# Query and key splits moved from VectorE to GpSimd, with a third buffer, in a chain of transformer blocks on one core

**Profiler page.** One profiled execution on the slowest core, in us unless ns is written; L12 is line 12 of the kernel. 1 busy time (PEld: TensorE's weight loads), 2 busy tenths in 40 slices (PEclk: granted clock), 3 DMA queues, 4 the chain that ended last, 5 costly groups with the idle time before them and its releaser, 6 DMA issues.

```text
span 398.6 us, 9595 instructions
## 1 busy us (share of the span) xinstructions
PE 355.0 (89%) x3246; PEld 210.8 (53%) x3246; DVE 324.3 (81%) x898; ACT 265.1 (67%) x594; POOL 140.8 (35%) x243
## 2 busy tenths in 40 slices
PE   6999999999999889977797867999889899989994
PEld 5775454545444478866286633444344344447664
DVE  6778989998996377895569585899999997579995
ACT  3446888888878567755507755778767787765751
POOL 8633754475100033342004323447555221280001
PEclk9999999999999999996999997899999999999999
DMA  7442332223420000002000203220321200000003
GB/s 221 126 106 67 82 103 75 72 51 102 130 86 2 2 0 3 0 16 66 0 2 21 62 2 102 59 62 22 82 61 28 75 2 4 2 0 2 0 2 105
DMA packets 35829, 19.99 MB, mean 50 GB/s; under 512 B 4150, under 2 KB 34790, under 8 KB 35782
## 3 DMA queue, kind: packets, MB, share of 16 engines
q1 hardware_dynamic: 34982, 17.81, 16.8%
q10 hardware_dynamic: 608, 1.18, 0.8%
q0 software_dynamic: 192, 0.39, 0.4%
HBM read 5.58 MB, written 1.05 MB: 17 GB/s over the span
## 4 chain that ended last, share of the span: by engine, by line
PE 55%; DVE 22%; issue 7%; ACT 6%; POOL 5%; DMA 3%; SPq 2%; ACTq 0%; POOLq 0%; DVEq 0%
PE pv_ps L1367 11%; PE s_ps L1321 10%; DVE negmax_sb L938 8%; PE s_ps L1424 4%; PE out_ps L1479 3%; PE s_ps L1447 3%; PE s_ps L1655 3%; PE s_ps L1330 3%; PE prep_ps L1277 2%; ACT probT_sb L643 2%; PE s_ps L1507 2%; DVE xn_sb L922 2%; SPq L462 2%; PE out_ps L1398 2%; PE prep_ps L1281 2%
## 5 line engine op out<-in xcount | busy, mean ns | idle before, releaser
L938 DVE TENSOR_REDUCE negmax_sb<-s_ps 128x2 bf16<-128x512 f32 x256 | 163.3, 688 | 25.1 <-PE s_ps L1330 24.8
L643 ACT ACTIVATE probT_sb<-s_ps 128x512 f32<-128x512 f32 x256 | 142.3, 596 | 35.0 <-PE s_ps L1321 32.5
L1321 PE MATMUL s_ps<-stack_sb 63*128 63x256 bf16 x512 | 90.2, 275 | 11.2 <-DVE negmax_sb L938 3.7
L1330 PE MATMUL s_ps<-stack_sb 62*128 62x256 bf16 x512 | 87.3, 275 | 1.9 <-DVE negmax_sb L938 1.4
L1367 PE MATMUL pv_ps<-probT_sb,v_aug_sb 128*32 128x256 f32 x1024 | 69.9, 391 | 0.5 <-ACT probT_sb L643 0.5
L1321 PEld LDWEIGHTS s_ps<-stack_sb 63*128 63x128 bf16 x512 | 31.0, 94 | 68.5 <-ACT probT_sb L643 41.9
L503 POOL TENSOR_SCALAR rstd_sb<-mv_sb 128x2 f32<-128x2 f32 x32 | 7.1, 222 | 118.0 <-DVE mv_sb L914 117.9
L1367 PEld LDWEIGHTS pv_ps<-probT_sb,v_aug_sb 128*32 128x32 f32 x1024 | 27.0, 110 | 25.8 <-issue 13.2
L1330 PEld LDWEIGHTS s_ps<-stack_sb 62*128 62x128 bf16 x512 | 29.6, 94 | 7.3 <-DVE negmax_sb L938 3.2
L665 ACT ACTIVATE qkf_sb<-prep_ps,b_qkv_sb 128x256 f32<-128x256 f32 x56 | 23.9, 470 | 11.9 <-PE prep_ps L1281 10.3
L1189 DVE SCALAR_TENSOR_TENSOR late_sb<-late_sb,level_sb,k_inv_sb 8x256 f32<-8x256 f32 x49 | 23.2, 474 | 1.8
(11 more groups left out here) (207 smaller groups left out, 647.2 us busy)
## 6 DMA issues: line engine op xcount, KB each, us to landing
stack_sb<-parts_sb SPq DMA_DIRECT2D x186, 64.0 KB, 2.1
x_all_sb<-x SPq DMA_DIRECT2D x4, 256.0 KB, 3.0
ctxT_sb<-ctxT ACTq DMA_DIRECT2D x2, 512.0 KB, 6.3
f_w_sb<-f_w SPq DMA_DIRECT2D x2, 512.0 KB, 3.7
out<-x_all_sb SPq DMA_DIRECT2D x4, 256.0 KB, 2.4
d_w_sb<-d_w SPq DMA_DIRECT2D x2, 320.0 KB, 3.6
w_att_sb<-w_att SPq DMA_DIRECT2D x2, 256.0 KB, 4.0
stack_sb<-maxrow_sb ACTq DMA_DIRECT2D x32, 4.0 KB
```

What stands on the lines that cost most here:

```text
L643: act.activation(probT[:, c % 8], s2_ps[c % 2][:, :, :], ACT.Exp, scale=DH ** -0.5).then_inc(exp_ready, 1)
L938: dve.tensor_reduce(negmax[:, n % 2, :, max_column(max_head(h))], first_bank(c)[:, :, :], axis=AX.X, op=ALU.max, negate=True).then_inc(max ...
L1321: i = pe.matmul(s2_ps[c % 2][:, k, :], stack[rows, s3, 1, h // 2, k * P:(k + 1) * P], stack[rows, s3, 0, h // 2, :], start=True, stop=True)
L1330: i = pe.matmul(first_bank(c)[:, k, :], stack[rows, s3, 0, hp, k * P:(k + 1) * P], stack[rows, s3, 1, hp, :], start=True, stop=True)
```

**Timings so far.**

| what | value |
|---|---|
| median of 3 runs | 403.68 us (401.4 to 405.24) |
| profiled execution, its own time | 400.37 us |
| its span, mean granted clock of TensorE | 398.6 us, 0.983 |
| busy: TensorE, VectorE, ScalarE, GpSimd | 355.0, 324.3, 265.1, 140.8 us |
| first attention, 0 to 140 us: TensorE, VectorE, GpSimd busy | 130.14, 114.42, 59.05 us |
| middle stage, 140 to 225 us: TensorE, VectorE, GpSimd busy | 73.81, 63.15, 24.98 us |
| 225 to 250 us: TensorE, VectorE busy, granted clock | 18.16, 17.44 us, 0.89 |
| 300 to 325 us: TensorE, VectorE, GpSimd busy | 23.07, 24.86, 9.26 us |

**Computes.**

```python
x = x + attn0(layernorm(x))                # 16 heads of 8
x = x + cross0(layernorm(x), ctx)          # one head of 128
x = x + experts(layernorm(x))              # gelu MLP on the first 512 tokens, 128 -> 1024 -> 128
x = x + attn1(layernorm(x))                # one head of 128, causal
x = x + cross1(layernorm(x), ctx, ctx)     # 16 heads of 8: the last attention
x = x + routed_ffn(layernorm(x))           # light MLP for all, heavy MLP for 128 of 256 tokens
```

**Change tried.**

- `qkf` gets a third buffer, used by the items of the last attention that are prepared in the middle stage; the wait for a free buffer follows the buffer's last user.
- The three splits that VectorE made for the last attention go to GpSimd: two into its loop of the middle stage, behind the rstd and value bias of the item three places on, one after that loop.
- The scaled rows `xr` of the last loop all go from VectorE to GpSimd, ahead of its split of the step.
- In the last loop the layer norm statistics are taken at head 10 of the step before (of the first one at head 1 as before), rstd for the next item stands ahead of GpSimd's split, and the normalised rows, their transpose and copy and the projection and its copy come one to two heads later.

```diff
-        qkf = sb("qkf", [P, 2, 2, S])
+        qkf = sb("qkf", [P, 3, 2, S])
...
+        def slot(n):
+            return 2 if WORK[n][0] == LAST and n < MID_END else n % 2
+        def before(n):
+            return max((j for j in range(n) if slot(j) == slot(n)), default=None)
...
         def split(eng, m):
-            n, u, w = m, m % 2, item(m) % 2
+            n, u, w = m, m % 2, slot(item(m))
...
-            def xr_late(b):
+            def xr_apply(b):
                 pool.wait_ge(rn_ready, b + 1)
-                pool.wait_ge(xrT_psum, b - 1)
+                if b >= 2:
+                    pool.wait_ge(xrT_psum, b - 1)
...
                         if layer(n - 2) == CAUSAL:
                             value_bias(n - 2)
+                        if layer(n - 3) == LAST:
+                            split(pool, many(n - 3))
                     value_bias(LAST_ITEM)
+                    split(pool, B + 2)
...
-                    elif 2 <= n < B or n >= B + AHEAD_C:
+                    elif 2 <= n < B or n == B + AHEAD_C:
                         rstd_step_(item(n))
                     add_bias(n)
                     if lo == B and n >= lo + 5:
                         z_norms(n - lo - 5)
+                    if lo == B and lo + AHEAD_C <= n < lo + B - 1:
+                        rstd_step_(item(n + 1))
+                    if lo == B and n >= lo + 5:
+                        xr_apply(n - lo - 5)
+                    if n not in FIRST:
+                        split(pool, n)
                     if lo == B and n == lo + 5:
                         heavy_bias_parts()
-                    if n not in FIRST:
-                        split(pool, n)
...
             for b in range(3, B):
                 z_norms(b)
-                if b >= B - 2:
-                    xr_late(b)
+                xr_apply(b)
...
             def qk_copy(n):
                 act.wait_ge(qk_psum, n + 1)
-                if n >= 2:
-                    if IS_MID[n - 2]:
-                        act.wait_ge(sc_psum, mid(n - 2) + 1)
+                j = before(n)
+                if j is not None:
+                    if IS_MID[j]:
+                        act.wait_ge(sc_psum, mid(j) + 1)
                     else:
-                        act.wait_ge(parts_ready, many(n - 2) + 1)
+                        act.wait_ge(parts_ready, many(j) + 1)
...
-                        if h == 3 and x is not None:
+                        if h == at(lo, 3, 5) and x is not None:
                             xnT_copy(x)
...
-                        if h == 7 and x is not None:
+                        if h == at(lo, 7, 8) and x is not None:
                             qk_copy(x)
...
-            def xr_apply(b):
-                dve.wait_ge(rn_ready, b + 1)
...
-                        if layer(i) == LAST and i != MID_END - 1:
-                            split(dve, many(i))
...
-                        if h == at(lo, 0, 1) and ln is not None and ln != 1:
+                        if lo == B and h == 10 and prepared(i + 1, lo):
+                            ln_stats(prepared(i + 1, lo))
+                        if (lo == 0 and h == 0 or (i, h) == (B, 1)) and ln is not None and ln != 1:
                             ln_stats(ln)
...
-                        if (i, h) == (B, 6):
-                            split(dve, B + 2)
-                        if h == 2 and ln is not None and ln != 1:
+                        if h == at(lo, 2, 3) and ln is not None and ln != 1:
                             ln_apply(ln)
...
-                            if h == 12:
-                                xr_apply(i - 2 - B)
...
-                        if h == 4 and x is not None:
+                        if lo == 0 and h == 4 and x is not None:
                             if prep_free:
                                 pe.wait_ge(*prep_free)
                             xn_transpose(x)
                             prep_free = (xnT_ready, x + 1)
                         if h % G == 1 and h >= G and has(i, lo):
                             weighted_sum(i, h // G - 1)
-                        if h == 7 and x is not None:
+                        if lo == B and h == 5 and x is not None:
+                            if prep_free:
+                                pe.wait_ge(*prep_free)
+                            xn_transpose(x)
+                            prep_free = (xnT_ready, x + 1)
+                        if h == at(lo, 7, 8) and x is not None:
                             qk_project(x)
```

More of the change, by code:

```diff
@@ L664, in qk_copy @@
                 for a in range(1 if layer(n) == CROSS else 2):
-                    act.activation(qkf[:, n % 2, a, :], prep_ps[:, a, :], ACT.Identity,
+                    act.activation(qkf[:, slot(n), a, :], prep_ps[:, a, :], ACT.Identity,
                                    bias=b_qkv[:, layer(n), a:a + 1]).then_inc(qk_ready, 2 if layer(n) == CROSS else 1)
```

**After the run.** Run time went down by 1.3%.

The kernel takes 398.53 us (median of 4 runs, 396.42 to 401.02) against 403.72 us before (4 runs, 401.4 to 405.24): the ratio is 0.9868, with a 95% interval of 0.9829 to 0.9907. That is 5.2 us less, 1.3% by the ratio; 10.2 us were forecast. The profiled execution after took 398.36 us, its span is 396.6 us and its mean granted clock 0.991.

A forecast was written before the change was run, and what follows sets the result against it. VectorE was taken to set the pace in the last attention. Savings of 4.5 + 5.7 + 0.7 + 0.5 = 11.4 us gave 403.7 to 392.3; with 1 us put back, 393.5 us was stated, range 388 to 400.5.

The forecast's parts named there:

- the forecast's mechanism: Entry into the last attention: GpSimd's split would end near 231, 7 us earlier, and TensorE's 2.5 us stack wait goes.
- the forecast counted 4.5 us: Entry into the last attention: 4.5 us counted of 5, from the 2.5 us stack wait and a 2.5 us VectorE block.
- what leaves VectorE there shortens the step: Last attention, 275 to 300 us: VectorE, busy 23.73 of 25.00 us, sets the pace, so removing its work saves time.
- 5.7 us for the scaled rows: Steps after the entry: scaled rows leaving VectorE save 1.5 us in each of three steps, 0.4 in three others.
- 0.7 us for rstd: Steps after the entry: statistics and rstd ahead of the split remove an estimated 0.7 us of waits for GpSimd.
- as long as TensorE does not become the limit first: Last attention: condition under which work leaving VectorE shortens the step; no size given.
- The late stacks in these steps: Five steps preparing a stack: GpSimd's longer chain delays each some 2 us, giving 405 us; chance of slower 0.07.
- The middle stage was forecast to gain 0.5 us net: Middle stage: two splits leave VectorE ahead of the normalised rows (4.4 us wait), against a later stack; 0.5 us net.
- the late stack: Expert stage: GpSimd's first split ends about 3.5 us later than VectorE's did, and the stack comes as much later.
- The 1 us put back for waits at the projection bank: Shared projection bank: its users move closer together, so 1 us is added for new waits.
- the stated range: Whole kernel: 388 to 400.5 us; chance of faster by over 1% 0.80, within 1% 0.13, slower 0.07.
- the 6.4 us counted for the steps: Steps after the entry: the 5.7 us for scaled rows and 0.7 us for waits for GpSimd, taken together.

**Why the prediction was right in direction and half in size.**

The main cause of the measured gain of 5.2 us is the entry into the last attention (from the first row maxima of the last loop to the normalisation of its second step), and there the forecast's mechanism held. The split of the third prepared item stood on VectorE at the seventh head of the loop's first step and ended 11.4 us after its input was written; GpSimd, free at that moment, ends it 4.3 us after. The 2.5 us wait of TensorE for the stack is gone. The entry fell from 24.39 to 18.96 us; the forecast counted 4.5 us, 5.4 were measured in these two executions. Part of that is the clock, which the forecast did not price, and so partly luck: 2.7 of the 5.4 us are TensorE's busy time, 18.23 before and 15.57 us after for about the same work. Before, TensorE's granted clock fell to 0.50 (1.2 GHz) in this stretch ahead of that wait and again behind it, after the change it stayed at 1.00 (2.4 GHz). In four other kernels with the same code in the entry the clock did fall; three took 21.2 us for it, 3.2 us less than before, and one 19.65 us.

The entry's split carries about two thirds of the gain by itself. With it alone moved, the kernel before took 400.22 us, 0.9913 of before (0.9868 with the whole change). But GpSimd then came late with rstd, TensorE waited 2.8 us for the normalised rows, ran at half clock for 6 us, and the entry took 23.10 us. With the statistics, the normalised rows and the projection at their later heads as well, the wait was 1.2 us, the entry 21.21 us and the kernel 399.48 us. Its ratio, 0.9916, is the same as without them, so the traces show the later heads at work in the entry, and the times of the whole kernel do not show a gain by them.

The step of the prediction that failed is its first: "what leaves VectorE there shortens the step", said of the full steps of the last loop. It was read from a busy share, 23.73 of 25 us. It gave the terms of 5.7 us for the scaled rows and 0.7 us for rstd, and the five full steps behind the entry gave 0.15 us (71.02 to 70.87 us). The runs show that VectorE's amount of work had little say in them. With the scaled rows put back on it, 4.0 us more work, the same steps took 70.57 us. With its row maxima taken over half of the keys, 18.1 us less work, they took 69.00 us: all that work gone gave 1.9 us. TensorE's busy time was 65.5 to 66.0 us in all four. So VectorE was nearly always busy without setting the pace: its work just fitted into steps in which TensorE's own took 13.1 to 14.0 us of 14.3 to 15.2 us (the first four of the five). The forecast had a condition for this ("as long as TensorE does not become the limit first") and did not price it: in the kernel before TensorE is busy 13.4 to 13.8 us in each of these four steps, so that 0.4 to 1.5 us a step were there to be won at most. The waits for rstd, 0.7 us in the forecast, did go: TensorE's waits for the normalised rows fell from 2.2 us to none in the five steps, but its waits for row maxima rose from 1.1 to 3.5 us. The late stacks in these steps, which the forecast named as the way to a slower kernel, did not come: no wait of TensorE for a stack shows in them.

What holds the steps above TensorE's own work is not one wait. When VectorE's statistics were moved away from the heads where TensorE waited for row maxima, those waits fell from 3.5 to 1.1 us and the waits for ScalarE's exponentials rose from 0.5 to 2.5 us; over seven steps nothing was won (96.76 us, 96.71 without the move).

The middle stage was forecast to gain 0.5 us net and lost about 1 us. Between the traces of before and after it looks even, 0.2 us won up to the expert stage and 0.5 us lost behind it, but the mean granted clock from the expert norm to the last loop was 0.94 before and 0.97 after. At the same 0.97 and with the same 45.02 us of TensorE's work, two kernels with these splits on VectorE took 55.31 us there, and the kernel after 56.33 us. The forecast named the late stack, but the trace after shows no wait of TensorE for a stack in this stage (one other kernel with the same code there waited 1.4 us for one at its end); what it shows is VectorE's own work beside GpSimd's split, and a wait for VectorE's normalised rows that grew from 4.4 to 5.3 us. Four normalisations of 128x128 that took 1.08 us before took 4.29 us, 3.2 us more, as much as the split that had left VectorE (2.9 us). With the split moved one item ahead their median fell from 1248 to 336 ns, that wait to 3.3 us and the stage to 55.10 us at 0.97, although two other normalisations became longer in their place. The Trainium skill's page "SBUF — State Buffer" says in its section "SBUF: two separate sides" that VectorE and GpSimd share a pair of ports, and that where a VectorE instruction is of a kind that uses the pair, whichever of the two engines starts first holds it for its whole instruction. The trace agrees: VectorE's instructions there lasted 1.25 us, about as long as one subtraction of the split (1.16 us), and the split's own instructions kept their length. The second split of the middle stage left VectorE waiting 2.4 us for TensorE in its place: the next residual update came 3.74 us after the normalised rows in both traces, so that split had not been on the path.

The 1 us put back for waits at the projection bank did not show: after the change the waits for the value copy at that bank are 0.9 us, 1.0 us before. (The sum of the forecast holds a slip: 392.3 and 1 us are 393.3, not 393.5 us.)

So, as far as the traces show, the time fell inside the stated range by the entry alone: of the 6.4 us counted for the steps nearly nothing came, and the range was wide enough for that.

What stays open: the whole change measured 0.5% less than the one with only the entry's split and the later heads, within overlapping intervals. The traces show no stretch in which the scaled rows or the middle splits gain it, but one trace a kernel cannot exclude a share of up to 2 us. The scaled rows were tried on VectorE only with the later heads; at the old ones, where VectorE was busy 15.17 of 15.29 us in one step, no run shows what moving them alone would give.

**What to carry to other kernels.**

An engine that is busy 95% of a stretch may only be keeping step with another: before work is taken off it, add up the other engines' work in one period, and see whether the period would fall. Look for the one place where work stands in the wrong order, here a split behind six heads of other work with a chain of transfers behind it; here that was worth more than all the balancing. And work moved to GpSimd runs beside VectorE's instructions from then on: look at which ones, since each of them may last as long as GpSimd's (here 1.25 instead of 0.34 us).

**What was not expected of the hardware.**

- Run to run the same kernel varied, loosely with its mean granted clock: 13 runs of before on one chip took from 401.08 us at a mean clock of 0.991 to 405.27 us at 0.979, 16 on another from 402.44 us at 0.987 to 408.06 us at 0.969. With the same code in the entry the clock stayed at 1.00 in the trace after, where TensorE's wait for the normalised rows was 0.8 us (entry 18.96 us), and fell to 0.50 in four others, behind waits of 1.2 to 1.4 us for the rows or a stack (19.65 to 21.21 us). The Trainium skill's page "TensorE: Matmul & The Clock Gate" says under "What's actually happening" that the array runs at 1.2 or 2.4 GHz by how busy it has been; the two levels in these windows agree.
- At the start, in code that the change does not touch, one pair of VectorE's normalisations beside GpSimd's clearing of a tile took 1.87 us in the profiled execution of before and 3.61 us after. That is 1.7 of the 3.3 us by which the two traces differ up to the expert norm; their spans differ by 2.0 us.
- GpSimd takes 1.58 us for a pair of scaled rows; VectorE took 2.25 us for a pair beside GpSimd's split, and its shortest instruction of the kind 0.33 us.
